# Head norms' inverses in layer 2: two products of rounded parts in place of one float32 product, one slot later

## The diff under test

The 0/1 matrix is copied once, rounded, by GpSimd. VectorE, after the reciprocal, writes a rounded copy of it (`NT_HIGH`) and the rounded rest (`NT_LOW`), each step waiting for the one before. TensorE multiplies each block of the 0/1 matrix with the low and with the high part, both summed in one bank, instead of one float32 product. The step moves from slot -10 to slot -9, for TensorE and for VectorE's multiplication of q and k.

```diff
-        {"H": -19, ... "sums": -11, "spread": -10, "split": -7,
+        {"H": -19, ... "sums": -11, "spread": -9, "split": -7,
...
+    head_spread_r = under("head_spread_r", [P, 2 * CC, P])
     head_spread = sb("head_spread", [P, 2 * CC, P])
...
+    inverse_parts = under("inverse_parts", [P, 4, S])
     TMP = sb("tmp", [P, 2, CC, S])
...
     NT = TMP[:, 0, 0, :]
+    NT_HIGH, NT_LOW = inverse_parts[:, 1, :], inverse_parts[:, 2, :]
...
         def spread_inverses(u):
+            if u == 2 * B:
+                pe.wait_ge(*pool_step.at("spread rows"))
             pe.wait_ge(*dve_step.at("inverse", u))
             for n, kind in enumerate(("q", "k")):
                 ps = bank(kind + "2", u)
                 for c in range(CC):
-                    mm = product(ps[:, c, :], head_spread[:, n * CC + c, :], NT, start=True, stop=True)
+                    heads_at = head_spread_r[:, n * CC + c, :]
+                    pe.matmul(ps[:, c, :], heads_at, NT_LOW, start=True, stop=False)
+                    mm = pe.matmul(ps[:, c, :], heads_at, NT_HIGH, start=False, stop=True)
                 mm.then_inc(*bank_filled(kind + "2", u))
...
             elif step == "sums":
                 dve.wait_ge(*act_read.at("sums", u))
-                dve.reciprocal(NT, NT).then_inc(*dve_step("inverse", u))
+                then(dve.reciprocal(NT, NT))
+                then(dve.tensor_copy(NT_HIGH, NT))
+                dve.tensor_tensor(NT_LOW, NT, NT_HIGH, ALU.subtract).then_inc(*dve_step("inverse", u))
...
             elif step == "H":
+                if u == 2 * B:
+                    pool.wait_ge(small_in, 16 * len(SMALL))
+                    pool.tensor_copy(head_spread_r[:, :, :], head_spread[:, :, :]).then_inc(*pool_step("spread rows"))
```

## What the kernel has to compute

```python
def _rms(x, w):
    return x * jax.lax.rsqrt(jnp.mean(x * x, axis=-1, keepdims=True) + EPS) * w
...
h = _rms(x, n1_w)
heads = lambda w_: (h @ w_.T).reshape(B, T, HEADS, HD).transpose(0, 2, 1, 3)
q = _rms(heads(wq), qn_w)
k = _rms(heads(wk), kn_w)
v = heads(wv)
scores = jnp.einsum('bhqd,bhkd->bhqk', q, k) * HD ** (-0.5)
scores = jnp.where(causal[None, None], scores, -jnp.inf)
attn = jax.nn.softmax(scores, axis=-1)
...                      # then a mixture of four experts on every token
```

## Where the time went without the edit

| | before |
|---|---|
| median of 3 runs | 1474.53 us |
| lowest, highest | 1472.26, 1478.32 us |
| profiled execution, span | 1473.2 us |
| TensorE matmul busy | 1353.8 us (92%) |
| weight load busy | 978.4 us (66%) |
| VectorE busy | 1031.9 us (70%) |
| ScalarE busy | 862.4 us (59%) |
| GpSimd busy | 565.8 us (38%) |

### One profiled run, no edit

One profiled execution on the slowest core, in us unless ns is written; L12 is line 12 of the kernel. 1 busy time (PEld: TensorE's weight loads), 2 busy tenths in 40 slices (PEclk: granted clock), 3 DMA queues, 4 the chain that ended last, 5 costly groups with the idle time before them and its releaser, 6 DMA issues. The chain is left out here.

```text
span 1473.2 us, 39314 instructions
## 1 busy us (share of the span) xinstructions
PE 1353.8 (92%) x16014; PEld 978.4 (66%) x16014; DVE 1031.9 (70%) x2592; ACT 862.4 (59%) x1405; POOL 565.8 (38%) x743
## 2 busy tenths in 40 slices
PE   8999999999979999999999999988998877858997
PEld 5677666666656768677687776755554544438997
DVE  4577777766776556565664554687799999847896
ACT  1355666667655465564655646555557776637774
POOL 4136775523241121232322311341333443542766
PEclk9799999999988999999999999999999999878999
DMA  8589887756351303211011020143786444115451
GB/s 157 89 149 181 145 168 120 130 109 89 47 76 21 45 4 58 36 19 45 3 44 45 2 53 3 46 107 97 124 190 116 96 82 68 38 54 199 143 183 62
DMA packets 100290, 126.79 MB, mean 86 GB/s; under 512 B 7900, under 2 KB 90099, under 8 KB 97552
## 3 DMA queue, kind: packets, MB, share of 16 engines
q1 hardware_dynamic: 96496, 118.84, 40.1%
q0 software_dynamic: 2032, 4.24, 0.9%
q10 hardware_dynamic: 1584, 1.20, 0.3%
HBM read 51.10 MB, written 9.51 MB: 41 GB/s over the span
## 5 line engine op out<-in xcount | busy, mean ns | idle before, releaser
L1015 ACT ACTIVATE probs<-eslot 128x1024 f32<-128x1024 f32 x188 | 192.5, 1024 | 105.7 <-PE eslot L728 101.8
L1594 POOL TENSOR_SCALAR_AFFINE_SELECT probs<-probs 128x512 f32<-128x512 f32 x128 | 82.8, 648 | 310.4 <-ACT probs L1013 310.1
L699 PE MATMUL mslot<-stack 48*128 48x256 f32 (+2 forms) x1110 | 167.7, 338 | 36.7 <-DVE mx L1251 25.9
L699 PEld LDWEIGHTS mslot<-stack 48*128 48x128 f32 (+1 forms) x1110 | 100.3, 191 | 127.9 <-issue 63.0
L1240 DVE TENSOR_REDUCE mx_blocks<-mslot 128x3 f32<-128x384 f32 x214 | 114.8, 554 | 57.5 <-PE mslot L699 40.7
L1527 POOL TENSOR_SCALAR ave<-amv 128x2 f32<-128x2 f32 x64 | 23.4, 366 | 303.3 <-DVE amv L1158 262.6
L1013 ACT ACTIVATE probs<-eslot 128x512 f32<-128x512 f32 (+1 forms) x256 | 111.6, 490 | 47.7 <-PE eslot L728 45.2
L728 PE MATMUL eslot<-stack 50*128 50x256 f32 (+1 forms) x1264 | 126.6, 277 | 7.3 <-ACT probs L1015 3.4
L743 PE MATMUL bank<-probs,v 128*32 128x256 f32 (+1 forms) x2048 | 126.6, 366 | 1.8 <-POOL probs L1594 1.0
L1257 DVE TENSOR_REDUCE mx<-mslot 128x4 f32<-128x1024 f32 x64 | 78.1, 1221 | 66.1 <-PE mslot L699 65.5
L543 PE MATMUL bank<-slot_rows_sb,l 128*32 128x256 f32 x2048 | 113.8, 380 | 0.0
(11 more groups left out here) (297 smaller groups left out, 3610.5 us busy)
## 6 DMA issues: line engine op xcount, KB each, us to landing
stack<-split SPq DMA_DIRECT2D x192, 256.0 KB
w<-in_w SPq DMA_DIRECT2D x16, 1024.0 KB, 6.0
stack<-split SPq DMA_DIRECT2D x96, 128.0 KB
slot_rows_sb<-in_proj SPq DMA_DIRECT2D x15, 256.0 KB, 5.4
slot_rows<-hTf SPq DMA_DIRECT2D x4, 650.0 KB, 5.3
slot_rows_sb<-slot_rows SPq DMA_DIRECT2D x4, 650.0 KB, 5.4
expert_rows<-slot_rows SPq DMA_DIRECT2D x8, 260.0 KB, 2.6
hT<-in_xT SPq DMA_DIRECT2D x8, 256.0 KB, 8.4
```

What stands on the lines that cost most here:

```text
L699: mm = pe.matmul(ps[:, first:first + m], queries(u, h, k)[:, qt * P:(qt + 1) * P], keys(u, h, k)[:, 0:m], start=clear, stop=clear or qt == ...
L1015: e = act.activation(PR[:, k, :, :, :].rearrange("p a k q -> p (a k q)"), ps[:, :, :, :].rearrange("p a k q -> p (a k q)"), ACT.Exp, scale ...
L1594: pool.affine_select(diagonal, diagonal, [[0, 2 * TT], [1, P]], ALU.is_ge, 0.0, base=0, channel_multiplier=-1)\
```

## Timing with the edit

Run time went up by 0.91%.

| | before | after |
|---|---|---|
| median of 12 runs each | 1472.51 us | 1485.65 us |
| lowest, highest | 1462.99, 1480.12 us | 1476.24, 1491.76 us |
| ratio after/before | | 1.0091, 95% interval 1.0067 to 1.0114 |
| profiled execution, span | 1473.2 us | 1488.8 us |

The change makes the kernel slower by 13 us, 0.9%. The profiled execution of the change is one of its slower ones (1490.63 us, with a mean granted clock of 0.950, the lowest of the twelve), so the clock stands a little lower in it than in most.

What follows compares the result with a forecast made beforehand. TensorE was taken to work nearly without a gap around the change, except for the spread's wait. Light units +4 us, the first -1, the last three 0 gave 1477 us, range 1466 to 1487; faster 0.2, same 0.5, slower 0.3.

Steps and rivals of the forecast that it cites:

- The wait moves, it does not vanish: Layer 2's light units: TensorE's 1.26 us wait for the reciprocal becomes a wait for VectorE's maxima before the next slot's scores.
- Saved work on TensorE, about 7 us: Spread in eight units: four float32 products, about 1.8 us, become eight products of rounded parts, 0.96 us.
- VectorE's parts, at most 0.84 us: VectorE's added copy and subtraction, ahead of the slot's two maxima: at most 0.84 us, from 0.42 us an operation.
- About 1.2 us lost in each unit that has no expert products beside it, 1 us gained in the first, 4 us in all: Three or four light units: next scores at 372.6 not 372.1 us, 0.96 us of products added; +4 us, first unit -1.
- A longer gap may bring the low clock to more units, 1 us each: TensorE behind the gap: the low clock may reach more units, 1 us each; not among the summed terms.
- The last three units cancel: Three units with experts behind them: the saved 0.8 us and the delayed maxima about cancel, 0 us.
- The other side, 1461 us, if TensorE's other work covers the delayed maxima: Five waits, about 7 us, and 7 us of passes both saved: 1461 us; a faster kernel was given 0.2.

## Afterwards

### Why the time fell inside the range, and which term the sum left out

The main cause of the 13 us: the change puts VectorE's copy and subtraction ahead of the row maxima, and takes the spread out of the time in which TensorE waits for those maxima. TensorE's gap there grows, to 2.1 to 2.7 us in the first five units of layer 2, and in seven of its eight units a stretch at the lower of TensorE's two clocks followed, of about 6 us in the third unit, whose reciprocal starts at 368 us. With reciprocal, copy and subtraction put behind the maxima, and nothing else altered, the kernel took 1471.3 us against 1485.7 us with the change and 1472.7 us for the kernel before, run beside it; TensorE was busy for 293.5 us in layer 2's stretch instead of 306.8 us, with as many instructions.

The forecast was 1477 us, 3 us above the kernel before, in a range up to 1487 us. The wait moved as foretold, but the time stands 13 us above before: that it still lies in the range is owed to the range's width and not to the sum, whose main term was missing. Point by point:

- *The wait moves, it does not vanish.* Right. TensorE's 7.5 us of waits for the reciprocal became 17.7 us of waits for the maxima.
- *Saved work on TensorE, about 7 us.* Nearly right: four float32 products of this shape, two instructions each, took 1.73 us from their start to the start of what follows (367.67 to 369.40 us in the run with unread products), 0.43 us a product, while products of parts start 0.118 us apart. Eight units so save 6.3 us. The Trainium skill says on the page "FP8 and Floating Point Precision", section "TensorE Precision Notes", that a true float32 product is four passes through the array; this case comes near it, with 3.7 times the 0.118 us. The saving lay where TensorE waited for VectorE, so it bought nothing.
- *VectorE's parts, at most 0.84 us.* Right: 0.29 and 0.42 us.
- *About 1.2 us lost in each unit that has no expert products beside it, 1 us gained in the first, 4 us in all.* The first unit gained 1.6 us; its clock had been low behind the gap before and was not after (0.93 and 1.00 over 25 us). The next four lost 2.6, 3.1, 1.6 and 1.1 us, 8.4 in all. The two terms behind the 1.2 us, scores 0.5 us later and 0.96 us of products, add up to 1.5 us, and the first of them was too large and not too small: the forecast put the next slot's scores 2.8 us behind the end of the reciprocal, with 1.94 us for the two maxima, but VectorE took 1.02 us for them in the unit at 368 us, where TensorE adds the mask, and the scores started 1.31 us behind the reciprocal (371.71 against 370.40 us). With the gap filled by unread products the scores came just as late, but the same four units differed from before by 1.2 us together. So the moved wait and the later products cost about 1 us there, and the low clock some 7 us.
- *A longer gap may bring the low clock to more units, 1 us each.* This is the term that was mis-sized: it was named as a possibility and left out of the sum. Behind the gap of 2.09 us the granted clock was at 0.50 for about 6 us, which is 3 us of lost work in that unit. Over the stretch the clock fell from 0.96 to 0.92: 0.08 of 329 us against 0.04 of 316 us is 26.3 against 12.6 us not granted, an estimate of 13.7 us more, beside the 12.7 us by which the stretch grew. The single executions say the same: the mean granted clock of the whole kernel was 0.958 over the twelve of the change and 0.966 over 31 of the kernel before, which makes about 62 and 50 us not granted, 12 us more, and their mean times are 1485.6 and 1473.5 us. Some of that clock fell while TensorE waited anyway and cost nothing: at the same clock of 0.966 two executions of the change took 1476.2 and 1480.7 us, and ten of the kernel before 1471.4 to 1477.6 us. With the gaps filled by 14 us of unread products the clock over the stretch was 0.97 and the kernel 8 us faster, which shows that gaps cost through the clock and not only by their length. The Trainium skill, "TensorE: Matmul & The Clock Gate", section "HAM oscillation — how this bites in real kernels", describes a wait after which the next work starts at the throttled clock; this case agrees in the unit of the 2.09 us gap, with 0.50 behind the gap and 1.00 before it and 7 us after, and not in the first unit, where the clock stayed at 1.00 behind a gap of 2.12 us.
- *The last three units cancel.* Wrong: they lost 2.4, 1.8 and 1.8 us. In the second of them TensorE waited 1.29 and 0.61 us for the maxima where before the spread had kept it busy, and the expert products behind it took 4.39 us, where the same group had taken 2.81 us. In each of the three the granted clock was 0.93 over a window of 25 us that had 1.00 before, 1.75 us not granted.
- *The other side, 1461 us, if TensorE's other work covers the delayed maxima.* It does not: there is no other work in that slot once its transposes are done. Even with the maxima put first, the kernel was no faster than before (ratio 0.9988, 0.9961 to 1.0015); 6.7 us of waits for a bank and 5.6 us for exponentials stood in TensorE's list instead.

How the loss divides between slot and parts: moving the slot alone cost 3.5 us (ratio 1.0023, interval 0.9990 to 1.0055, so perhaps nothing), the parts alone in the old slot 7 us, both together 13 us. Whether the two cost more together than apart is not shown, as these intervals overlap with the sum of 10.7 us.

What stays open: which gap lowers the clock. Two gaps of 2.12 us in the changed kernel differed, the first followed by full clock and the second by a low one. And with the parts alone, the spread in its old slot, the gap in the unit at 368 us was 2.05 us and the clock stayed at 1.00, where the change has 2.09 us and half clock. So the runs show that the gap ahead of the scores brings the low clock in most units and that filling or removing it takes most of that away, but not what in such a gap decides.

### What to carry to other kernels

An operation that lies inside another wait costs little, here nothing that could be saved; before making it cheaper or moving it, look at what the engine would do instead in that time, and at what else the engine that feeds it does first. In an engine's fixed order, put the work that another engine waits for next (here the maxima) ahead of the work that is needed a slot later (here the reciprocal and its parts). A gap on TensorE can cost a stretch of half clock on top of its own length, and in this case that was the larger part, so read the granted clock in windows behind each new gap.

### What the runs showed of the hardware that was not expected

Adding work made the kernel faster: 64 more matmul instructions of 128 x 256, four unread float32 products in each of eight units and 14 us in all, took the changed kernel from 1485.7 to 1477.3 us, with the clock over layer 2 going from 0.92 to 0.97. And the length of a gap on TensorE did not tell what the clock did behind it: a gap of 2.09 us was followed by half clock for about 6 us, two gaps of 2.12 us by a low clock in one unit and by full clock in another, and a gap of 2.05 us, with the spread in its old slot, by full clock.
